# Decoder of 12 blocks on one core: weights packed by the host and fetched a layer ahead, closed form for one routing threshold, inverse roots on ScalarE in one attention

## The chip, the cores and the metric

The kernel runs on one NeuronCore of a Trainium2 chip. Its engines are PE (TensorE: matrix products and transposes), DVE (VectorE), ACT (ScalarE: activations from tables), POOL (GpSimd) and SP, which here only issues DMAs. The metric is the device time of one execution in microseconds (us); a number of several runs is their median.

## The reference, cut to what matters

The input is x [16, 256, 128], a context [16, 64, 128] and a mask; everything is float32. Four layers of three blocks follow each other, twelve blocks in all, each of the form x = x + block(layernorm(x)), one after the other:

```python
layer 0: attn (16 heads of 8, rope, causal), xattn (low-rank additions to the weights), ffn (10 experts, top 2 + 2 shared)
layer 1: attn (ternary weights, q and k normalised), xattn (16 heads of 64, masks), ffn (8 gated experts of 176, top 2)
layer 2: attn (16 heads of 64, one k and v), xattn (a router picks 64 of 256 tokens), ffn (8 gated experts of 256, top 2)
layer 3: attn (linear, elu + 1), xattn (16 heads of 64), ffn (8 experts of 512, relu, entmax weights)
```

Two pieces of it matter below. In layer 1's attention, q and k of each head (20 heads together, 8 numbers each) are divided by their root mean square:

```python
def rms_norm(x):
    return x * jax.lax.rsqrt(jnp.mean(x * x, axis=-1, keepdims=True) + eps)
```

In layer 3's mixture, the weights of 8 experts per token come from a threshold tau that is found by 25 halvings:

```python
def entmax_bisect(X, n_iter=25):               # alpha = 1.5
    Xs = X * 0.5
    tau_lo, dm = max(Xs) - 1.0, 1.0 - (1.0 / 8) ** 0.5
    for _ in range(n_iter):
        dm = dm * 0.5
        f_m = sum(maximum(Xs - (tau_lo + dm), 0.0) ** 2) - 1.0
        tau_lo = where(f_m * f_lo >= 0.0, tau_lo + dm, tau_lo)
    p = maximum(Xs - tau_m, 0.0) ** 2          # tau_m: the last tau_lo + dm tried
    return p / sum(p)
```

## The kernel before, in words

x stays on chip in the tile `X` from the first block to the last. The program is written for each engine by hand with semaphores, stage after stage: `start` (x, context, constants, and the normalised and turned context `ctxnT`), the twelve blocks in the order of `LAYERS`, `finish`. Every stage ends in a barrier of all engines (`end_stage`, lines 126 to 128).

Every block begins with `load_and_turn` (lines 131 to 180). It waits in `end_stage`. Then SP issues every second DMA of a list (line 140) and ACT the others (line 145); meanwhile POOL and DVE fill tiles with constants (lines 162 and 167). When all loads have arrived, PE turns weight matrices through the identity tile `ident` (line 155), since the weights lie in memory as output by input, and DVE copies the turned tiles (line 175). A function `extra` may follow on DVE. A second `end_stage` closes it. Nothing of a stage's weights is loaded before this point, and no stage's own work runs beside it. `turn_weights` (line 584) makes the lists of loads and turns for a matrix. `L0_attn` and `L1_attn` call `load_and_turn` a second time to turn the wide output weights, `start` does so for the normalised context.

`self_attention_small` (line 877) is the attention of `L0_attn` and `L1_attn`, a loop over pairs of batch entries (16 phases), software-pipelined: q, k and v of one entry are made while another's scores are. In `L1_attn` (`ternary`) the weights are first rounded to three levels on DVE (`ternary_weights`, line 1179). Then, for each entry, DVE squares q and k and sums (lines 1090 and 1091, `mean_squares`), POOL turns the 128x40 sums into inverse roots by one addition and four powers of 128x10 (lines 996 to 1001, `root`), two of them in each of its first two steps of a phase, and DVE multiplies q and k by them and by the gains (`rotate`). POOL also takes the inverse root of the layer norm (`Norm`, lines 213 and 214), behind those powers.

`mixture` is the block with experts. It goes through the 32 token tiles in four supers of eight (T = 8). For every chunk of 128 hidden units and half a super, PE multiplies up (lines 2447, 2450), ACT activates (line 2548), DVE multiplies by the expert's weight per token (`weigh`, line 2623), PE multiplies down (line 2469) `LAG` = 3 chunks later out of a ring of `RING` = 6 hidden tiles. So the order is written by hand, chunk by chunk. A super has M = 2N chunks (64 for the N = 32 of `L3_ffn`). While the chunks of one super run, the next super is prepared at fixed chunk positions: its norm, its turned tokens, its logits, and its routing. `Routing.dve` is a generator: between two chunks DVE runs one piece of it, up to the next `yield`. For the first super nothing runs beside it. For `L3_ffn` the generator is `entmax` (lines 2735 to 2766): 25 pieces of nine dependent DVE instructions, one per halving, on tiles of 128x64 (8 tokens of a partition by 8 experts) and 128x8. The routings of the other three mixtures compare all 8x8 pairs of experts in tiles of 128x512.

## Time and profile before

| what | value |
|---|---|
| median of 3 runs | 6606.08 us (6604.91 to 6615.39) |
| the profiled execution | 6605.78 us |
| its span (first to last instruction) | 6603.9 us |
| PE, DVE, ACT, POOL busy in it | 87%, 47%, 34%, 17% |
| mean granted TensorE clock | 0.919 of full speed |

The page gives shares over the whole span, which mixes stages with different limits. The rows of the section further down are shorter stretches of it. "Busy" is the time in which an engine executes; PEld is PE's loading of weights, which lies beside its products. PEclk is the clock that PE was granted, as a share of the full one.

### The profile page before, as it was taken

The numbers are of one execution on the slowest core, as the hardware profiler recorded it, in microseconds if no ns is written. First come the engines' busy times: TensorE is split into PE (matmuls) and PEld (weight loads), VectorE is DVE, ScalarE is ACT, GpSimd is POOL, SyncE is SP. The second block draws the span as 40 slices with busy tenths as digits, with TensorE's granted clock in tenths as the row PEclk, the third lists the DMA queues.
The fourth block names the chain that finished last, engine by engine and source line by source line (L and its number), as shares of the span: only waits on it lengthen the run. The fifth ranks groups of instructions, "written<-read, shape, count | busy, mean of one in ns | idle before, by whom it ended". The sixth has DMA issues, their size and how long they took to land. (4 is left out here: it accounts for less than half of the span.)

```text
span 6603.9 us, 76642 instructions
## 1 busy us (share of the span) xinstructions
PE 5732.4 (87%) x28507; PEld 3187.2 (48%) x28507; DVE 3112.6 (47%) x7189; ACT 2231.4 (34%) x3992; POOL 1100.8 (17%) x1534
## 2 busy tenths in 40 slices
PE   6998979997998899999979888877789769975999
PEld 3445644443454455555543355555534347762333
DVE  4663433333664544454435444446555433337653
ACT  2331124442332444444414344431133213322334
POOL 1220000001543233333310033330000000000000
PEclk8997879997998999999989899998889869997999
DMA  0000010000000000000000000000000000000000
GB/s 27 1 0 3 0 33 0 0 0 1 1 0 13 1 1 1 1 1 1 1 14 0 8 1 1 1 5 0 16 4 1 2 13 1 0 26 0 0 1 13
DMA packets 35536, 32.40 MB, mean 5 GB/s; under 512 B 9898, under 2 KB 28291, under 8 KB 34972
## 3 DMA queue, kind: packets, MB, share of 16 engines
q1 hardware_dynamic: 20346, 18.79, 1.0%
q10 hardware_dynamic: 14882, 9.48, 0.5%
q8 instruction: 196, 3.21, 0.2%
q14 instruction: 112, 0.92, 0.0%
HBM read 26.16 MB, written 2.10 MB: 4 GB/s over the span
## 5 line engine op out<-in xcount | busy, mean ns | idle before, releaser
L2469 PE MATMUL expert_sum<-hidden,w 128*128 128x512 f32 x1536 | 827.5, 622 | 32.2 <-DVE hidden L2623 31.8
L2623 DVE TENSOR_TENSOR hidden<-hidden,weight_wide 128x512 f32<-128x512 f32 (+1 forms) x736 | 508.0, 692 | 644.1 <-ACT hidden L2548 633.6
L2548 ACT ACTIVATE hidden<-hidden_up,b 128x512 f32<-128x512 f32 x576 | 395.9, 687 | 683.6 <-PE hidden_up L2450 683.5
L2450 PE MATMUL hidden_up<-tokens_T,w 128*128 128x512 f32 x1152 | 602.1, 605 | 0.0
L2469 PEld LDWEIGHTS expert_sum<-hidden,w 128*128 128x128 f32 x1536 | 269.5, 192 | 352.4 <-issue 247.6
L1648 ACT ACTIVATE probs_T<-scores_T 128x1024 f32<-128x1024 f32 (+1 forms) x256 | 236.0, 922 | 353.2 <-PE scores_T L1636 352.3
L2450 PEld LDWEIGHTS hidden_up<-tokens_T,w 128*128 128x128 f32 x1152 | 222.4, 195 | 275.1 <-issue 250.4
L794 ACT ACTIVATE probs_T<-scores_T 128x1536 f32<-128x1536 f32 x128 | 185.8, 1451 | 409.4 <-PE scores_T L776 409.4
L726 DVE TENSOR_REDUCE negmax<-work 128x4 f32<-128x1024 f32 (+1 forms) x192 | 233.2, 1219 | 155.0 <-PE work L717 154.8
L2615 DVE TENSOR_TENSOR hidden<-hidden_up,gate 128x512 f32<-128x512 f32 (+1 forms) x224 | 154.7, 690 | 307.8 <-ACT gate L2543 307.4
L1688 PE MATMUL values<-probs_T,V 128*64 128x256 f32 (+1 forms) x2048 | 251.7, 366 | 50.4 <-ACT attn_out_T L1717 48.6
L1670 POOL TENSOR_TENSOR probs_added<-probs_T 128x512 f32<-128x512 f32 x128 | 168.9, 1319 | 732.5 <-ACT probs_T L1648 704.2
L457 ACT ACTIVATE probs_T<-scores_T 128x512 f32<-128x512 f32 (+1 forms) x256 | 125.6, 491 | 480.9 <-PE scores_T L447 472.9
L776 PE MATMUL scores_T<-Q_slots,QK_T 32*128 32x512 f32 x768 | 287.7, 638 | 0.0
L1636 PE MATMUL scores_T<-QT,KT 64*128 64x256 f32 (+1 forms) x2048 | 257.1, 371 | 26.3 <-PEq L128 10.1
L2543 ACT ACTIVATE gate<-hidden_up 128x512 f32<-128x512 f32 (+1 forms) x224 | 133.8, 597 | 420.5 <-PE hidden_up L2447 420.4
L713 PE MATMUL work<-K_slots,QK_T 32*128 32x512 f32 x768 | 260.2, 690 | 4.0 <-DVE negmax L726 4.0
L447 PE MATMUL scores_T<-QT,KT 128*128 128x256 f32 x768 | 263.2, 432 | 0.0
L213 POOL TENSOR_SCALAR rstd<-mean_var 128x2 f32<-128x2 f32 (+1 forms) x136 | 30.3, 223 | 1396.2 <-DVE mean_var L198 1395.3
L1756 DVE TENSOR_TENSOR attn_out_T<-work,attn_out_T 128x1024 f32<-128x1024 f32 x64 | 78.4, 1225 | 383.7 <-PE work L1733 383.7
L1587 DVE TENSOR_REDUCE negmax<-work 128x2 f32<-128x640 f32 x256 | 199.1, 820 | 126.5 <-PE work L1558 126.5
L376 PE MATMUL work<-KT,QT 128*128 128x128 f32 (+1 forms) x768 | 220.4, 416 | 30.7 <-DVE negmax L400 30.7
(434 smaller groups left out, 10756.5 us busy)
## 6 DMA issues: line engine op xcount, KB each, us to landing
w<-L_ffn_W_dram SPq DMA_DIRECT2D x2, 2048.0 KB
out_dram<-X SPq DMA_DIRECT2D x1, 2048.0 KB, 8.7
sel_f<-c_sel_dram SPq DMA_DIRECT2D x1, 1024.0 KB
w<-L_ffn_sW_dram ACTq DMA_DIRECT2D x2, 512.0 KB
wq<-L_xattn_Wq_dram SPq DMA_DIRECT2D x2, 512.0 KB
wkv<-L_xattn_Wkv_dram ACTq DMA_DIRECT2D x1, 1024.0 KB
w_raw<-L_ffn_gate_up_proj_dram ACTq DMA_DIRECT2D x2, 512.0 KB
w_gate<-n_kernel_gating_EDF_dram SPq DMA_DIRECT2D x1, 1024.0 KB
```

Source lines behind the costliest of these rows:

```text
L376: last = nc.tensor.matmul(heads[:, i:i + run, :], self.QT[:, bi, self.qi(h), t * P:(t + 1) * P], self.KT[:, bi, self.ki(h):self.ki(h) + ru ...
L447: last = nc.tensor.matmul(out, keys, self.QT[:, bi, self.qi(h), q0:q0 + nq], start=False, stop=True)
L713: nc.tensor.matmul(bank[:, a * 512:(a + 1) * 512], self.QK[g, bi, 0, t * P:(t + 1) * P], self.Ks[g, j0:j0 + nj, 0:nk], start=True, stop=False)
L726: nc.vector.tensor_reduce(own, bank[:, :].rearrange("p (a j k) -> p a j k", a=2, k=nk), AX.X, ALU.max).then_inc(order.free(("rows", fi, u) ...
L776: return nc.tensor.matmul(m.st_bank[:, bank, :], self.QK[self.group(g), bi, 1, q0:q0 + P], self.Qs[self.group(g), bi, j:j + nj, q0:S], sta ...
L1636: last = nc.tensor.matmul(m.st_bank[:, a, c:c + nq], self.kt(bi, p, a, k0, P), self.QT[self.half(a), bi, p, q0:q0 + nq], start=not self.ct ...
L1648: nc.scalar.activation(self.PT[:, n % 3, :, 0:cols], m.st_bank[:, :, 0:cols], ACT.Exp, scale=self.scale).then_inc(m.sem.exp_done, 1)
L1688: last = nc.tensor.matmul(m.o_bank[self.half(a), q0:q0 + nq], self.V[:, bi, x, h * self.HD:(h + 1) * self.HD], self.PT[:, n % 3, a, c:c + ...
L2450: nc.tensor.matmul(m.up_banks[j % 4][0:x.rows, :], x.up, mine, start=True, stop=True).then_inc(sem.hidden_full, 1)
L2469: nc.tensor.matmul(m.y_banks[g % 2][:, :], x.down, hidden[0:x.rows, j % RING, :], start=c == 0 and down_bias is None, stop=c == N - 1).the ...
L2548: nc.scalar.activation(hidden[0:x.rows, j % RING, :], m.up_banks[j % 4][0:x.rows, :], x.act, bias=0.0 if x.bias is None else x.bias).then_ ...
L2623: nc.vector.tensor_tensor(own, own, wide[0:x.rows, n % 3, :], ALU.mult).then_inc(sem.scaled, 1)
```

## The change

The computed function is the same. Three parts.

**Loads.** The host packs all weights of a stage, already turned where the stage wants them turned, into one array [128, width] (`packed`). A class `Held` has the stage's tile, one DMA on SP's queue and a semaphore of its own. `begin` takes the place of `load_and_turn`: barrier, fills, optional turns, a wait of ACT, PE and DVE for the stage's tile, barrier. At the start of each layer SP issues the DMAs of its three stages in their order, ahead of the first stage's barrier (in layer 0 after `start`). The exception is `L1_ffn`, whose tile is allocated and fetched just before its own `begin`. Widths in float32 per partition, and megabytes:

| stage | width | MB | stage | width | MB |
|---|---|---|---|---|---|
| L0_attn | 640 | 0.33 | L2_attn | 2369 | 1.21 |
| L0_xattn | 1666 | 0.85 | L2_xattn | 1281 | 0.66 |
| L0_ffn | 10488 | 5.37 | L2_ffn | 6216 | 3.18 |
| L1_attn | 400 | 0.20 | L3_attn | 784 | 0.40 |
| L1_xattn | 4230 | 2.17 | L3_xattn | 5264 | 2.70 |
| L1_ffn | 4552 | 2.33 | L3_ffn | 8368 | 4.28 |

All turns of weights are gone but those of `L1_attn` (two of qkv, two of the output), whose rounding needs the weights unturned. The turned context comes from the host as well (`ctx_turned`, 0.5 MB); the eight turns of the normalised context stay. The host also lays out `L0_attn`'s output weights, so that its second `load_and_turn` is gone, and `L1_ffn`'s rests, so that its two memsets are. The product of `L0_xattn`'s low-rank parts, the masks of `L1_xattn` and all fills stay.

```diff
+class Held:
...
+    def __init__(self, m, ctx, stage):
+        nc = m.nc
+        self.fields, width = FIELDS[stage]
+        self.arrived = m.arrived[stage]
+        self.tile = ctx.enter_context(nc.sbuf_tensor(m.unique(stage + "_weights"), [P, width], F32))
+        self.m, self.stage, self.count = m, stage, 1
+        if stage == "L1_xattn":
+            self.mask = ctx.enter_context(nc.sbuf_tensor(m.unique("masks8"), [P, B * SC + B], U8))
+            self.count = 2
+
+    def fetch(self):
+
+        m, nc, stage = self.m, self.m.nc, self.stage
+        nc.sync.dma_start(self.tile[:, :], m.t[stage + "_weights"]).then_inc(self.arrived, 16)
+        if stage == "L1_xattn":
+            nc.sync.dma_start(self.mask[:, :], m.t["L1_xattn_masks"]).then_inc(self.arrived, 16)
+        return self
...
+def begin(m, held=None, turns=(), extra=None):
...
         @block.scalar
         def _(act):
-            for dst, src in loads[1::2]:
-                nc.scalar.dma_start(dst, src).then_inc(sem.loaded, 16)
-            act.wait_ge(sem.loaded, 16 * len(loads))
+            if held:
+                held.wait(act)
 
         @block.tensor
         def _(pe):
...
+        for first in range(0, len(LAYERS), 3):
+            with ExitStack() as layer:
+                held = {stage: Held(m, layer, stage) for stage in LAYERS[first:first + 3] if stage not in ALONE}
+                if first == 0:
+                    with narrow_banks(m):
+                        start(m, t)
+                for stage in held:
+                    held[stage].fetch()
+                for stage in LAYERS[first:first + 3]:
+                    banks = wide_banks if stage in WIDE else small_banks if stage in SMALL else \
+                        mixed_banks if stage in MIXED else narrow_banks
+                    with banks(m), ExitStack() as own:
+                        RUN[stage](m, held[stage] if stage in held else Held(m, own, stage).fetch())
```

**The threshold.** `entmax` compares each of the 8 scores with each other (8x8 pairs); for the set of scores at least as large as each one it works out the count, the mean and the rest of the variance, from which the threshold of the largest valid set follows. One inverse root is POOL's; two empty pieces stand between its order and its use.

```diff
                     pool.wait_ge(sem.stats_ready, s + 1)
                     link(nc.gpsimd.tensor_scalar(rstd[:, :], mv[:, :, 1], EPS, None, ALU.add))
                     nc.gpsimd.tensor_tensor(rstd[:, :], rstd[:, :], m.minus_half[:, 0:T], ALU.pow).then_inc(sem.rstd_ready, 1)
+                    routing.pool(pool, s)
...
+        link(nc.vector.tensor_reduce(one[:, :], logits[:, :, :], AX.X, ALU.max))
+        link(nc.vector.tensor_tensor(xs, logits[:, :, :], self.wide(one), ALU.subtract))
+        link(nc.vector.tensor_scalar(xs, xs, 0.5, -2.0, ALU.mult, ALU.max))
         yield
+        link(nc.vector.tensor_tensor(pairs, other, mine, ALU.is_ge))
+        yield
+        nc.vector.tensor_reduce(inv, pairs, AX.X, ALU.add)
+        link(nc.vector.tensor_tensor(least, pairs, other, ALU.mult))
+        link(nc.vector.reciprocal(inv, inv))
+        yield
+        nc.vector.tensor_tensor(pairs, least, other, ALU.mult)
+        link(nc.vector.tensor_reduce(mean, least, AX.X, ALU.add))
+        link(nc.vector.tensor_tensor(mean, mean, inv, ALU.mult))
+        yield
+        link(nc.vector.tensor_reduce(rest, pairs, AX.X, ALU.add))
+        link(nc.vector.tensor_scalar(rest, rest, -1.0, 1.0, ALU.mult, ALU.add))
+        nc.vector.tensor_tensor(t, mean, mean, ALU.mult)
+        link(nc.vector.tensor_tensor(rest, rest, inv, ALU.mult))
+        link(nc.vector.tensor_tensor(rest, rest, t, ALU.add))
+        yield
+        link(nc.vector.tensor_tensor(t, mean, xs, ALU.subtract))
+        link(nc.vector.tensor_tensor(t, t, t, ALU.mult))
+        link(nc.vector.tensor_tensor(fits, t, rest, ALU.is_le))
+        link(nc.vector.tensor_tensor(t, fits, mean, ALU.mult))
+        link(nc.vector.tensor_reduce(low[:, :], t, AX.X, ALU.min))
+        yield
+        link(nc.vector.tensor_tensor(t, t, self.wide(low), ALU.is_equal))
+        link(nc.vector.tensor_tensor(t, t, fits, ALU.mult))
+        link(nc.vector.tensor_tensor(t, t, rest, ALU.mult))
+        nc.vector.tensor_reduce(one[:, :], t, AX.X, ALU.max).then_inc(sem.ms_ready, 1)
+        yield
+        yield
+        dve.wait_ge(sem.rms_ready, s + 1)
+        link(nc.vector.tensor_tensor(one[:, :], one[:, :], root[:, :], ALU.mult))
+        link(nc.vector.tensor_tensor(low[:, :], low[:, :], one[:, :], ALU.subtract))
+        link(nc.vector.tensor_tensor(t, xs, self.wide(low), ALU.subtract))
         link(nc.vector.scalar_tensor_tensor(t, t, 0.0, t, ALU.max, ALU.mult))
...
+        link(nc.vector.tensor_reduce(one[:, :], t, AX.X, ALU.add))
+        yield
+        link(nc.vector.reciprocal(one[:, :], one[:, :]))
+        link(nc.vector.tensor_tensor(t, t, self.wide(one), ALU.mult))
         link(nc.vector.scalar_tensor_tensor(w, t, 1e-9, t, ALU.is_gt, ALU.mult))
...
+        pool.wait_ge(self.m.sem.ms_ready, s + 1)
+        self.m.nc.gpsimd.tensor_tensor(self.root[:, :], self.one[:, :], self.m.minus_half[:, 0:self.T], ALU.pow
+                                       ).then_inc(self.m.sem.rms_ready, 1)
```

**The roots of `L1_attn`.** POOL's `root` is gone. DVE scales the sums itself; ACT takes Ln and Exp of all 128x40 at once, behind its probabilities of the phase; DVE corrects the result by one Newton step of three instructions. A table set with both functions is loaded ahead of the loop.

```diff
+                    def inverse_root(ti):
+                        act.wait_ge(sem.ms_ready, ti + 1)
+                        link(nc.scalar.activation(log[:, :, :], ms[:, :, :], ACT.Ln))
+                        nc.scalar.activation(root[:, :, :], log[:, :, :], ACT.Exp, scale=-0.5).then_inc(sem.rms_ready, 1)
...
+                        if ph.tokens and ternary:
+                            inverse_root(ph.tokens.n)
...
-                        nc.vector.tensor_reduce(ms[:, :, :], rot[:, :, :, :], AX.X, ALU.add).then_inc(sem.ms_ready, 1)
+                        link(nc.vector.tensor_reduce(ms[:, :, :], rot[:, :, :, :], AX.X, ALU.add))
+                        nc.vector.tensor_scalar(ms[:, :, :], ms[:, :, :], 1.0 / HD, EPS32, ALU.mult, ALU.add
+                                                ).then_inc(sem.ms_ready, 1)
...
-                            dve.wait_ge(sem.rms_ready, 4 * (ph.tokens.n + 1))
-                            link(nc.vector.tensor_tensor(ms[:, :, 0:H], ms[:, :, 0:H],
+                            dve.wait_ge(sem.rms_ready, ph.tokens.n + 1)
+                            link(nc.vector.scalar_tensor_tensor(fix[:, :, :], root[:, :, :], -0.5, root[:, :, :],
+                                                                ALU.mult, ALU.mult))
+                            link(nc.vector.tensor_tensor(fix[:, :, :], fix[:, :, :], ms[:, :, :], ALU.mult))
+                            link(nc.vector.scalar_tensor_tensor(root[:, :, :], fix[:, :, :], 1.5, root[:, :, :],
+                                                                ALU.add, ALU.mult))
+                            link(nc.vector.tensor_tensor(root[:, :, 0:H], root[:, :, 0:H],
                                                          gain[:, :].unsqueeze(1).broadcast_to([P, QT, H]), ALU.mult))
-                            link(nc.vector.tensor_tensor(src, src, ms[:, :, :].unsqueeze(3).broadcast_to([P, QT, qk, HD]),
```

## Rows read from the trace of the kernel before

**Rows 1.** The page: busy time of each engine; all DMA packets.

```profile
PE 5732.4 (87%) x28507; PEld 3187.2 (48%) x28507; DVE 3112.6 (47%) x7189; ACT 2231.4 (34%) x3992; POOL 1100.8 (17%) x1534
...
DMA packets 35536, 32.40 MB, mean 5 GB/s; under 512 B 9898, under 2 KB 28291, under 8 KB 34972
```

**Rows 2.** Windows, columns in the first line: eight stage starts, the sum of twelve.

```profile
core 0: us, PE busy (x) PEld busy (x) DVE busy (x) ACT busy (x) POOL busy (x), PEclk, DMA share, GB/s
0.00:50.34 50.34, 7.31 (x21) 3.53 (x21) 13.85 (x58) 0.03 (x1) 8.39 (x18) 1.00 0.31 87
526.81:542.00 15.19, 4.61 (x16) 2.78 (x16) 4.06 (x15) 0.00 (x0) 1.64 (x5) 0.50 0.11 22
872.79:897.43 24.64, 0.32 (x1) 0.18 (x1) 1.00 (x6) 0.00 (x0) 0.00 (x0) 0.50 0.72 216
1578.02:1602.58 24.56, 1.40 (x4) 0.65 (x4) 12.13 (x51) 0.00 (x0) 5.58 (x9) 0.53 0.03 8
2130.82:2151.62 20.80, 0.00 (x0) 0.00 (x0) 3.68 (x8) 0.04 (x1) 3.23 (x10) 0.50 0.36 101
...
4776.86:4792.67 15.81, 0.00 (x0) 0.00 (x0) 0.00 (x1) 0.00 (x0) 0.00 (x0) 0.53 0.67 201
...
5396.05:5408.40 12.35, 0.00 (x0) 0.00 (x0) 1.19 (x3) 0.00 (x0) 3.14 (x5) 0.50 0.60 171
5907.40:5927.12 19.72, 0.31 (x1) 0.18 (x1) 0.20 (x3) 0.02 (x1) 0.00 (x0) 0.59 0.70 214
sum 254.08, PE 39.28 PEld 18.69 DVE 57.25 ACT 0.35 POOL 25.15; mean PE 3.27 PEld 1.56 DVE 4.77 ACT 0.03 POOL 2.10
```

**Rows 3.** Timeline (start, us, instruction, idle before it): POOL in `start`, SP in `L0_ffn`.

```profile
40.15 6.04 POOL L162 MEMSET V<- 128x5120 f32 x9 [8.91 <-POOLq L128]
...
874.32 1.39 SPq L140 DMA_DIRECT2D w<-L_ffn_W_dram  x2
...
875.75 13.78 SPq L140 DMA_DIRECT2D b_raw<-L_ffn_b_dram  x1
```

**Rows 4.** Windows: two stretches with loads alone, in `start` and `L0_ffn`.

```profile
3.21:17.73 14.52, 0.00 (x0) 0.00 (x0) 0.00 (x0) 0.00 (x0) 0.00 (x0) 1.00 1.00 283
875.38:892.83 17.45, 0.00 (x0) 0.00 (x0) 0.00 (x0) 0.00 (x0) 0.00 (x0) 0.50 1.01 304
```

**Rows 5.** Timeline: roots of `L1_attn`'s first entry; ACT's Ln in `L1_xattn`.

```profile
1609.93 7.70 POOL L1001 TENSOR_TENSOR ms<-ms,minus_half 128x10 f32<-128x10 f32 x4
...
1618.78 0.60 DVE L202 TENSOR_SCALAR xn<-X,mean_var,rstd 128x128 f32<-128x128 f32 x2 [8.57 <-POOL rstd L214]
...
2163.15 0.22 ACT L1986 ACTIVATE square_logs<-square_sums 128x16 f32<-128x16 f32 x1
```

**Rows 6.** Windows of `L3_ffn`: first routing; 32 chunks with routing, 32 without.

```profile
5945.10:5998.45 53.35, 0.00 (x0) 0.00 (x0) 45.12 (x240) 0.02 (x1) 0.00 (x0) 0.50 0.00 0
6206.90:6283.00 76.10, 65.36 (x143) 23.66 (x143) 58.98 (x232) 26.32 (x42) 0.00 (x0) 1.00 0.00 1
6500.20:6561.00 60.80, 60.80 (x143) 25.00 (x143) 22.77 (x33) 26.30 (x42) 0.00 (x0) 1.00 0.00 0
```

**Rows 7.** Groups of instructions by line and shape: busy us, mean ns | idle before.

```profile
L2685 DVE TENSOR_TENSOR pairs<-logits 128x512 f32<-128x512 f32 x4 | 2.7, 686 | 11.4 <-ACT logits L2519 11.4
...
L2508 POOL TENSOR_TENSOR token_rstd<-token_rstd,minus_half 128x8 f32<-128x8 f32 x16 | 27.0, 1685 | 1.3
```

**Rows 8.** Windows of loops: `L0_attn`, `L1_attn`, `L3_attn`.

```profile
100.00:526.00 426.00, 414.37 (x2730) 208.14 (x2728) 256.09 (x374) 154.62 (x252) 108.58 (x152) 0.99 0.00 1
1670.00:2130.00 460.00, 445.01 (x2824) 229.49 (x2820) 285.95 (x497) 162.31 (x320) 207.75 (x229) 0.92 0.00 1
...
5209.15:5396.05 186.90, 116.09 (x400) 75.76 (x400) 75.94 (x256) 32.47 (x56) 10.14 (x16) 0.66 0.00 0
```

**Rows 9.** ACT's table loads at two lines: duration ns, first and last start.

```profile
L1842 ACT ACT_TABLE_LOAD  x2: 1283/1283/1283, 2151.6 to 3767.1; - x2
...
L232 ACT ACT_TABLE_LOAD  x9: 1283/1283/1283, 50.3 to 5373.4; - x9
```

More of the change, by code:

```diff
@@ L167, in _ @@
                 nc.vector.memset(dst, value)
-            dve.wait_ge(sem.loaded, 16 * len(loads))
+            if held:
+                held.wait(dve)
             for n, (src, dst) in enumerate(turns):
@@ L906, in self_attention_small @@
             yms = sb("yms", [P, QT], F32)
-            loads.append((gain[:, :], rms_gain.partition_broadcast(P)))
-            ternary_weights(m, sb, loads, [(raw, width), (raw_out, D)])
-            loads = []
+            ternary_weights(m, sb, held, [(raw, width), (raw_out, D)])
         def widen(dve, link):
-            nc.vector.memset(wide_out[:, :, :], 0.0)
+            if ternary:
+                nc.vector.memset(wide_out[:, :, :], 0.0)
             link(nc.vector.memset(heads.shift[:, :], 0.0))
             heads.fill_shift()
-            for c in range(2):
+            for c in range(2 if ternary else 0):
                 nc.vector.tensor_copy(
@@ L918, in widen @@
                     raw_out[:, 0, :].rearrange("p (u i a e) -> p u i a e", u=2, a=2, e=HD)[:, :, :, c])
-        load_and_turn(m, loads, turns, extra=widen)
-        load_and_turn(m, [], [(wide_out[:, u, :], Wo[:, u, :]) for u in range(2)])
+        if ternary:
+            begin(m, None, turns, extra=widen)
+            begin(m, None, [(wide_out[:, u, :], Wo[:, u, :]) for u in range(2)])
+            nc.scalar.preload_act_table_set("natural_log_exp_and_others")
+        else:
+            begin(m, held, extra=widen)
         cos, sin = (m.rope_cos, m.rope_sin) if not ternary else (m.rope_cos, m.rope_sin_back)
@@ L1498, with L2_xattn, L3_xattn, prepare @@
+def L2_xattn(m, held):
+    def prepare(sb, w):
+        w.q, w.k, w.v, w.o = (held[x] for x in ("q", "k", "v", "o"))
+    cross_attention(m, 8, held, prepare, step=4, table=held["factors"], router=True)
+def L3_xattn(m, held):
+    def prepare(sb, w):
+        w.q, w.k, w.v, w.o = (held[x] for x in ("q", "k", "v", "o"))
+        w.bq, w.bk, w.bv, w.bo = (held["b" + x] for x in "qkvo")
+        begin(m, held)
+    cross_attention(m, 64, held, prepare, step=2)
 class Wide:
@@ L2096, in wide_attention, with L1_xattn @@
     wide_pipeline(m, emit)
-def L1_xattn(m, t):
+def L1_xattn(m, held):
     nc = m.nc
@@ L2213, in L3_attn @@
         nc.gpsimd.memset(v1[:, :, :, D:D + 1], 1.0)
[L2214 to L2215 removed]
+        begin(m, held)
         with nc.Fori(0, GROUPS) as g:
@@ L2838, in L1_ffn @@
+        mixture(m, chunks, routing, down_bias=b2, router=rW, router_bias=rb, fixed=(1.0 / SH,) * SH)
+def L1_ffn(m, held):
+    E = 8
+    with ExitStack() as ctx:
+        G, U, W2 = (held[x] for x in ("gate", "up", "down"))
+        Gr, Ur, W2r = (held[x] for x in ("gate_rest", "up_rest", "down_rest"))
+        routing = Routing(m, ctx, "top of softmax", held["lower"])
+        begin(m, held)
         chunks = []
         for p in range(E // 2):
-            chunks += [Chunk(GU[:, 1, e, :], W2[:, e, :], ACT.Silu, gate=GU[:, 0, e, :], pick=e) for e in (2 * p, 2 * p + 1)]
@@ L2862, in L2_ffn @@
+            chunks.append(Chunk(Ur[:, p, :], W2r[:, p, :], ACT.Silu, gate=Gr[:, p, :], pick=E + p))
+        mixture(m, chunks, routing, router=held["router"])
+def L2_ffn(m, held):
+    E, C = 8, 2
+    with ExitStack() as ctx:
+        Wg, Wu, W2 = (held[x] for x in ("gate", "up", "down"))
+        routing = Routing(m, ctx, "softmax of top of softmax", held["lower"])
+        begin(m, held)
         chunks = [Chunk(Wu[:, e, c * P:(c + 1) * P], W2[:, e, c, :], ACT.Silu, gate=Wg[:, e, c * P:(c + 1) * P], pick=e)
```

479 lines of the change are left out of this document (187 added, 292 removed).

## The prediction

> **What bounds the kernel now.** I read the page first. PE is busy 87% of the span, DVE 47%, ACT 34%, POOL 17% [rows 1]: inside the loops PE sets the pace, and work of the other engines that moves there is worth nothing unless PE waits for it. The remaining 13% are what to look for, so next I cut the trace at the last X add of each stage and the first BATCH_NORM_STATS of the next, one stretch for each of the twelve starts (eight of them and the sum of all in [rows 2]). They sum to 254.08 us, with PE busy 39.28 and DVE 57.25: a twenty-fifth of the program in which nearly everything waits, in `L0_ffn`, `L2_ffn` and `L3_ffn` with the DMA engines at 0.67 to 0.72 busy and hardly another. The timeline inside them names what ends each wait [rows 3]: loads, and POOL's fills. Last I read the two other places the edit touches: `L3_ffn`'s routing [rows 6] and the inverse roots of `L1_attn` [rows 5].
>
> All durations are of one execution, 6605.78 us: span 6603.9 and 1.9 around it. Its distance to the median of 6606.08 is 0.3 us, so nothing is corrected.
>
> **Part 1, loads ahead.** What stays of a start without load or turn: X add to the first instruction of the block takes 874.32 − 872.79 = 1.5 us [rows 2, 3]; behind the block one more barrier and the first statistics, for which I take 1.6 (an estimate from the same barrier). So 3.1 us, and to it what still stands in the block:
> - `L2_ffn` 3.1, `L3_ffn` 3.2: nothing but this (their loads run a whole layer ahead, over 500 us, against 8 to 10 us of transfer). `L0_ffn` 4.4: DVE's fills and copies, busy 1.00 [rows 2], now alone.
> - Stages whose fills remain: `L0_xattn` 8.25 (POOL 1.64, then the product of the low-rank parts, for which I take 3.5 of DVE's 4.06), `L2_xattn` 4.8 (the same fill), `L3_xattn` 6.35 (POOL 3.14), `L1_xattn` 7.0 (POOL 3.23, then a fifth of DVE's 3.68 that waits for it) [rows 2].
> - Stages that come first in their layer are fetched right before their own barrier, so their load stays exposed, as does that of `L1_ffn`, whose tile isn't held. Rate: 304 GB/s over the load of `L0_ffn` [rows 4]; about 1.0 us from issue to flow. `L1_ffn`: 2.33 MB / 304 = 7.7, + 1.0 + 3.1 = 11.8. `L2_attn`: 1.21 MB: 4.0 + 1.0 + 3.1 = 8.1. `L3_attn`: 0.4 MB: 1.3 + 1.0 + 3.0 = 5.3. `L1_attn`: of 24.56 us, DVE's ternary rounding and turned copies are busy 12.13 [rows 2] and stay in their order; only the scattered loads get shorter: 23.6.
> - The start of the program: x, contexts and constants now come with 0.5 MB more, at 283 GB/s + 1.8 us (I take 1.4, part lies beside x) [rows 4]; eight turns of contexts go (−3.7). POOL's memset of V, 6.04 us from 40.15 on [rows 3], then begins at 37.9 and ends at 43.9, and the second turning stage behind it is gone: 45.7.
>
> After: 45.7 + 8.25 + 4.4 + 23.6 + 7.0 + 11.8 + 8.1 + 4.8 + 3.1 + 5.3 + 6.35 + 3.2 = 131.6. Gain 254.1 − 131.6 = **122.5 us**. The seven transfers that now flow beside computing move 19 MB at DMA engines that are else idle (5 GB/s over the program [rows 1]); SP issues them and nothing else inside the loops waits for SP. I put that at nothing, between 0 and the price of rival A.
>
> Of the load that stays exposed: 2.33 MB in rows of 18 KB flowed at 304 GB/s if they go as the big ones did [rows 4]. The Trainium skill, "DMA: Bandwidth & Descriptors", section "Bandwidth", has 341 GB/s for a 1 MB transfer and 425 for 16 MB; by that the transfer of `L1_ffn` would be an estimated 6 to 6.5 us, some 1.5 less. The rows here are below the page's rate, and they are what I use.
>
> **Part 2, the threshold in closed form.** Two places. (a) The first super's routing is exposed: 53.35 us with PE at 0.00 and 240 DVE instructions [rows 6], 0.222 us each. After: six operations on 128x512 pairs at 0.70 (686 ns for one such [rows 7]) are 4.2; about 26 on 128x64 or 128x8, at the 0.222 above and 0.26 for the larger, are 6.3; a reciprocal, which I take at two of these, 0.5; POOL's power 128x8 1.68 [rows 7] and two handovers 0.2. Sum 12.9. Gain **40.4 us**. (b) The other three supers route beside the previous super's chunks: 32 chunks take 76.10 us with routing and 60.80 without (the last super), with the clock full in both [rows 6]. PE is the bound at 60.80 (busy 60.80); with routing DVE is busy 58.98 of 76.10, and each of 25 steps puts nine dependent instructions, about 2.0 us, in front of the weighing that PE's down products wait for. A chunk of PE is 60.80 / 32 = 1.90; DVE's own is 22.77 / 32 = 0.71; 0.71 + 2.0 = 2.7 is more than 1.9 for 25 chunks, which gives 20, and less what the ring of finished chunks absorbs the 15.3 seen. After, ten steps, of which the heaviest hold two pair operations or five small ones, up to 2.0 with gaps; four such steps run DVE at most 4 × (2.7 − 1.9) = 3 us behind, and the ring of LAG 3 holds 3 × 1.9 = 5.7. So nothing is left of the 15.3: gain 3 × 15.3 = **45.9 us** less an estimated 0.3. From both sides: the residual is 0 to 2 us a super. Between the two empty steps POOL's 1.68 us is waited for by DVE: its producer is 2 × 1.9 us away, so it costs nothing; without the empty steps it would be 1.7.
>
> **Part 3, roots by ScalarE in `L1_attn`.** Before, POOL's chain is four powers, 7.70 us, and the second entry's normalised tile comes at 1618.78 behind 8.57 us of DVE idle [rows 5]. After: one Ln, one Exp on 128x40 (0.22 to 0.3 each; 0.22 for such a Ln on 128x16 [rows 5]), three small corrections 0.25 each; POOL is free for the normaliser's own root. The first of them comes 7.4 us earlier. Gain **7.4 us**, once, since later passes of the loop are overlapped. In the steady phases PE is busy 445.01 of 460.00 us [rows 8], POOL's roots beside it; DVE 285.95 of 460, so 16 × 0.8 us more there is hidden; ACT 162.31 of 460, so two more operations are too. I put the steady part at 0, from −15 (all of PE's idle time of that stretch) to +13 (all of DVE's 16 × 0.8 late).
>
> Sum: 122.5 + 7.4 + 40.4 + 45.6 = 215.9; 6605.8 − 215.9 = **6390 us**, of which 6388 are span. With the stall of the loads gone the next thing late in each start is the fill or barrier named above; inside, PE.
>
> **Rivals.**
> A. *SP stands still behind its own big fetches.* SP's next issue behind the large ones took 13.78 us in `L0_ffn` [rows 3]. If the three fetches of a layer are issued in a row and SP is held until the earlier ones are nearly through, SP comes late to the barrier of the layer's first stage. For: that row. Against: it followed loads cut into short rows, here each partition is one long row. Price: up to 14 us in layer 0 (6.55 MB), and at the same 2.1 us a MB 5 in layer 1, 11 in layer 2 (5.1 MB) and 15 in layer 3 (7.4 MB), less 3 that lie beside the exposed load: +42, 6432. Chance 11%.
> B. *The inverse roots change ACT's table twice a pass.* The trace has nine loads of 1283 ns at line 232 [rows 9], eight of them in `L3_attn`, one for each pass of its loop. In `L1_attn` the probabilities' Exp and the roots' Ln then alternate: 16 passes × 2 × 1.28 = 41 us, exposed at worst: 6431. Against: a set that holds both is loaded ahead of the loop. Chance 5%. The Trainium skill, "ScalarE activation tables: per-element evaluation and per-set limits", section "Table sets in the compiler and the runtime", says that the back end places the loads per block by the longest run; by that a set with both functions serves the whole loop, and the trace agrees: `L1_xattn` and `L2_attn`, which name it ahead at line 1842, load it twice in all [rows 9].
> C. *Clock given back in `L1_attn`.* From 1670 to 2130 its granted clock is 0.92, in `L0_attn`'s like stretch 0.99; and POOL is busy 207.75 against 108.58 [rows 8]. If POOL's roots leave PE idle long enough for the clock to fall, the dips go: 460 × 0.07 = −32: 6358. Chance 9%. Against: each pass ends in a barrier, which stays.
> D. *Slower: the borders of the passes fall to the lower clock in both small attentions, as in `L3_attn`*, whose 186.90 us run at 0.66 [rows 8]. Place: the barrier between passes, now with ACT's chain at its end. 426 us at 0.99 and 460 at 0.92 are 845 us of full clock; at 0.66 they take 1280 instead of 886, +394: 6784. It outweighs the gain once the mean of the two stretches is below 845 / (886 + 216) = 0.77. Nothing in `L0_attn`'s loop changes, so 2%.
> E. *The starts keep half of their time*, because something that the trace doesn't name (the sequencers' own time at the head of a new block) lay hidden beside the loads: half of part 1 is 61 us: 6451. Against: in `L2_ffn`'s start the DMA engines are busy 0.67 of 15.81 us, which leaves 5.2 for all else [rows 2]. Chance 3%.
>
> **How the numbers follow.** Forecast 70%, A 11, C 9, B 5, E 3, D 2. The range takes C's end and A's and B's: 6356 to 6432, which leaves under 2 in 10 outside. A measurement of this kernel tells 0.2%, 13 us, from no change; every case but D is beyond it: faster 0.97, same 0.01, slower 0.02.
>
> **What would show it.** Right: `L2_ffn`'s and `L3_ffn`'s starts at 3 to 4 us, `L1_ffn`'s near 12; the first routing 13 us and the four supers of `L3_ffn` all at 61 per 32 chunks; the second tile of `L1_attn` 7 us earlier. Wrong: SP's issues as the last arrival at a layer's first barrier (A); table loads inside the loop (B); a granted clock in `L1_attn` off 0.92 (C, D); starts that keep 10 us or more with no DMA in flight (E).

## The result, and the profile after

| | before | changed |
|---|---|---|
| median | 6605.49 us (4 runs) | 6400.07 us (6398.21 to 6413.36, 4 runs) |
| ratio | | 0.9691, 95% interval 0.9674 to 0.9707 |
| span of the profiled execution | 6603.9 us | 6397.5 us |

The forecast was 6390 (6356 to 6432), its span 6388. The page of the changed kernel, busy times and packets:

```profile
span 6397.5 us, 75368 instructions
...
PE 5694.2 (89%) x28420; PEld 3178.5 (50%) x28420; DVE 2969.5 (46%) x6329; ACT 2236.9 (35%) x4023; POOL 979.0 (15%) x1458
...
DMA packets 9689, 34.55 MB, mean 5 GB/s; under 512 B 1052, under 2 KB 6684, under 8 KB 8372
```

There are 7% more bytes than before, in about a quarter of the packets [rows 1]. The starts of the stages, cut at the same two instructions as [rows 2]:

```profile
core 0: us, PE busy (x) PEld busy (x) DVE busy (x) ACT busy (x) POOL busy (x), PEclk, DMA share, GB/s
0.00:46.66 46.66, 2.73 (x8) 1.39 (x8) 12.91 (x43) 0.04 (x1) 8.38 (x18) 1.00 0.54 176
523.06:531.48 8.42, 2.04 (x8) 1.78 (x8) 2.08 (x8) 0.00 (x0) 1.63 (x5) 0.50 0.00 0
862.29:866.28 3.99, 0.00 (x0) 0.00 (x0) 0.80 (x4) 0.00 (x0) 0.00 (x0) 0.52 0.00 2
1543.81:1569.70 25.89, 1.40 (x4) 0.65 (x4) 15.50 (x51) 0.03 (x1) 5.57 (x9) 0.52 0.26 97
2100.16:2108.99 8.83, 0.00 (x0) 0.00 (x0) 3.67 (x8) 0.04 (x1) 5.07 (x10) 0.50 0.00 0
3334.99:3345.92 10.93, 0.00 (x0) 0.00 (x0) 0.00 (x1) 0.00 (x0) 0.00 (x0) 0.60 0.58 213
3687.83:3695.78 7.95, 0.00 (x0) 0.00 (x0) 0.77 (x3) 0.03 (x1) 1.42 (x9) 0.55 0.82 317
4354.50:4359.23 4.73, 0.00 (x0) 0.00 (x0) 1.66 (x4) 0.00 (x0) 1.63 (x5) 0.50 0.01 2
4701.58:4705.18 3.60, 0.00 (x0) 0.00 (x0) 0.00 (x1) 0.00 (x0) 0.00 (x0) 0.61 0.00 0
5115.21:5120.46 5.25, 0.00 (x0) 0.00 (x0) 0.01 (x2) 0.22 (x1) 0.10 (x1) 0.84 0.70 253
5307.71:5313.97 6.26, 0.00 (x0) 0.00 (x0) 1.19 (x3) 0.00 (x0) 3.13 (x5) 0.50 0.00 0
5811.29:5814.65 3.36, 0.00 (x0) 0.00 (x0) 0.00 (x0) 0.00 (x0) 0.00 (x0) 1.00 0.00 0
sum 135.87, PE 6.18 PEld 3.81 DVE 38.58 ACT 0.36 POOL 26.95; mean PE 0.51 PEld 0.32 DVE 3.22 ACT 0.03 POOL 2.25
```

Read the last column first: where it is 0 to 2, no load is waited for any more; where it is 97 and up, the stage is the first of its layer, or `L1_ffn`. The starts gave 254.08 − 135.87 = 118.2 us. The rest of the program, by the stretches between these starts:

| stretch | before | changed | gain |
|---|---|---|---|
| twelve starts | 254.1 | 135.9 | 118.2 |
| `L1_attn` without its start | 528.2 | 530.5 | −2.2 |
| `L3_ffn` without its start | 676.8 | 582.8 | 93.9 |
| the ten other stages | 5144.8 | 5148.3 | −3.5 |
| span | 6603.9 | 6397.5 | 206.4 |

`L3_ffn`: the exposed routing of the first super, then half a super (32 chunks) with a routing beside it, then the last 32 chunks whose routing is done, in windows of the changed kernel:

```profile
5832.60:5845.20 12.60, 0.00 (x0) 0.00 (x0) 9.83 (x33) 0.03 (x1) 1.64 (x1) 0.50 0.00 1
...
6017.80:6080.05 62.25, 62.25 (x145) 25.58 (x144) 32.31 (x70) 26.27 (x41) 2.01 (x1) 0.98 0.00 1
6214.35:6277.35 63.00, 62.42 (x160) 25.87 (x159) 22.75 (x33) 28.21 (x44) 0.00 (x0) 1.00 0.00 0
```

Against 53.35 and 76.10 in [rows 6]: 240 instructions have become 33 and one on POOL, and the half super with routing is as short as one without. (The last two windows go from one X add to the next; the like stretch before was 77.5.)

`L1_attn`: timeline of the second entry's preparation in the changed kernel (start, us, instruction, idle before it):

```profile
1576.91 0.24 ACT L1025 ACTIVATE ms_log<-ms 128x40 f32<-128x40 f32 x1 [1.30 <-DVE ms L1103]
1577.18 0.24 ACT L1026 ACTIVATE inverse_roots<-ms_log 128x40 f32<-128x40 f32 x1
...
1578.69 0.60 DVE L232 TENSOR_SCALAR xn<-X,mean_var,rstd 128x128 f32<-128x128 f32 x2 [1.15 <-POOL rstd L244]
```

The normalised tile comes 1578.69 − 1569.70 = 9.0 us into the stage; before it was 1618.78 − 1602.58 = 16.2 [rows 5]. That is the 7 us of the forecast, and the stage is none the shorter for it. Where they went is below.

### The profile page after: what moved, and what is told of

Read it like the earlier page. It is cut to its first block and busy times, and to the rows that moved or that the text cites. A ratio compares the mean times of both kernels' runs of the same rounds, so it can differ in the third digit from the quotient of the medians.

```text
span 6397.5 us, 75368 instructions
## 1 busy us (share of the span) xinstructions
PE 5694.2 (89%) x28420; PEld 3178.5 (50%) x28420; DVE 2969.5 (46%) x6329; ACT 2236.9 (35%) x4023; POOL 979.0 (15%) x1458
## 5 line engine op out<-in xcount | busy, mean ns | idle before, releaser
L2417 PE MATMUL expert_sum<-hidden,L_ffn_weights 128*128 128x512 f32 (+1 forms) x1600 | 856.7, 619 | 0.0
L2497 ACT ACTIVATE hidden<-hidden_up,L_ffn_weights 128x512 f32<-128x512 f32 x576 | 395.9, 687 | 630.3 <-PE hidden_up L2398 630.2
L2398 PE MATMUL hidden_up<-tokens_T,L_ffn_weights 128*128 128x512 f32 x1152 | 598.4, 602 | 0.0
L2417 PEld LDWEIGHTS expert_sum<-hidden,L_ffn_weights 128*128 128x128 f32 (+1 forms) x1600 | 281.8, 191 | 309.2 <-issue 276.7
L2398 PEld LDWEIGHTS hidden_up<-tokens_T,L_ffn_weights 128*128 128x128 f32 x1152 | 221.4, 194 | 273.5 <-issue 246.0
```

Of the source, the lines that this page charges most:

```text
L2398: nc.tensor.matmul(m.up_banks[j % 4][0:x.rows, :], x.up, mine, start=True, stop=True).then_inc(sem.hidden_full, 1)
L2417: nc.tensor.matmul(m.y_banks[g % 2][:, :], x.down, hidden[0:x.rows, j % RING, :], start=c == 0 and down_bias is None, stop=c == N - 1).the ...
L2497: nc.scalar.activation(hidden[0:x.rows, j % RING, :], m.up_banks[j % 4][0:x.rows, :], x.act, bias=0.0 if x.bias is None else x.bias).then_ ...
```

## The experiments

Each is an edit of the changed kernel. Every row of the table has five runs, and its ratio is to nine runs of the kernel before on the same chip, so that the ratios compare where the medians of two chips do not. Three further edits ran once each (6401.5, 6406.1 and 6406.3 us), all within the spread of the changed kernel; of them only a start or a stage of the trace is read.

| run | median, us | ratio to before (95%) | starts, sum |
|---|---|---|---|
| changed, again | 6409.0 | 0.9689 (0.9667 to 0.9712) | 135.8 |
| changed, third time | 6411.6 | 0.9700 (0.9676 to 0.9725) | 135.3 |
| roots on POOL | 6414.0 | 0.9688 (0.9669 to 0.9708) | 136.9 |
| 25 halvings | 6486.6 | 0.9800 (0.9783 to 0.9817) | 135.8 |
| nothing ahead | 6455.0 | 0.9749 (0.9730 to 0.9767) | 181.8 |
| unread products, first form | 6448.8 | 0.9748 (0.9730 to 0.9765) | 193.2 |
| short starts | 6388.8 | 0.9661 (0.9639 to 0.9682) | 126.0 |
| short starts, again | 6381.2 | 0.9652 (0.9635 to 0.9668) | 126.5 |
| short starts, unread products | 6399.0 | 0.9676 (0.9655 to 0.9696) | 127.8 |

**The changed kernel again.**

> The changed kernel once more, so that the others of this series stand beside it. If the clock's dips in layer 1's attention fall differently from run to run, its time spreads over some 10 us and its median stays near 6400; if they are fixed by the program, each pass of that loop is as long as in the first trace (five long ones of 30 to 39 us, the others 26.9).

Five runs from 6400 to 6431, and the sum of the starts within 0.1 us of the first trace's. In `L1_attn` the same five passes of the loop are long, the 4th 42.0 us instead of 38.8, and the stage took 533.6 us for 530.5. Most of the spread lies elsewhere, and it is the clock: `L0_attn`, in which nothing changed, took 476.40 us in the first trace and 498.28 in this one, 14 of these 22 us in its first pass (83.3 and 97.4). Windows of the stage, first the changed kernel, then its second trace:

```profile
46.66:523.06 476.40, 453.79 (x2848) 222.40 (x2848) 277.96 (x416) 165.90 (x273) 111.64 (x160) 0.95 0.02 7
```

```profile
46.35:544.63 498.28, 473.31 (x2848) 231.30 (x2848) 277.35 (x416) 165.94 (x273) 111.29 (x160) 0.92 0.02 7
```

The same instructions, PE busy 20 us longer at 0.92 of the clock instead of 0.95. So beside a stage's length I compare its length times the granted clock, which is the time that it would take at full clock if PE were busy all through, and its passes at full speed. Where PE idles at the lower clock, the product counts a microsecond of waiting as half a one.

**Roots on POOL again in `L1_attn`.**

```diff
+                            if ph.tokens and ternary and s < 2:
+                                root(ph.tokens.n, 2 * s)
+                                root(ph.tokens.n, 2 * s + 1)
...
-                        if ph.tokens and ternary:
-                            inverse_root(ph.tokens.n)
```

> The changed kernel with the inverse roots of layer 1's attention on POOL again (four powers an entry), all else as changed. The prediction's step: the first pass of the loop starts 7.4 us later, the full-speed passes take 27.0 instead of 26.9, the program is 7 us slower. Rival (what the traces suggest): the first pass is 5 to 6 us later, but the passes that dip to the lower clock fall as before the change, and the stage takes 528 instead of 530 us, the program 6398 to 6402.

The ratio is the changed kernel's. Windows of the stage without its start, in the kernel before, the changed one (with two passes of its loop) and this one:

```profile
1602.58:2130.82 528.24, 490.44 (x2976) 248.18 (x2976) 313.54 (x560) 175.60 (x353) 238.24 (x256) 0.87 0.00 1
```

```profile
1699.77:1726.92 27.15, 26.30 (x181) 13.51 (x180) 20.44 (x39) 10.84 (x24) 6.84 (x11) 1.00 0.01 2
...
1726.92:1765.72 38.80, 37.71 (x194) 18.38 (x195) 20.59 (x40) 11.71 (x25) 6.93 (x11) 0.74 0.00 1
...
1569.70:2100.16 530.46, 498.57 (x2976) 251.14 (x2976) 326.30 (x624) 181.66 (x385) 109.65 (x176) 0.86 0.00 1
```

```profile
1578.31:2122.20 543.89, 505.96 (x2976) 253.61 (x2976) 312.76 (x560) 175.71 (x353) 237.73 (x256) 0.84 0.00 1
```

POOL's work falls by half (238 to 110) and PE's time does not. A pass at full clock is 27.2 us in all three. Length times clock, from unrounded shares, is 458.7 before, 458.0 here and 454.7 with ACT's roots, and 454.5 in both repeats of the changed kernel. So ACT's roots are worth 3 to 4 us of full clock, once, ahead of the loop. The granted clock is 0.50 over that whole stretch, so this is some 6 us of its time. The stage took 543.89 us here, neither of the two lengths expected, and the medians of the two kernels can't tell 7 us. What the length shows instead is which passes fall to the lower clock, and for how long (38.8 us for the one above; a pass behind a barrier that kept the full clock took 29.4 in another trace). In every trace of this stage it is two to five of the fourteen long passes, mostly the 4th, 8th and 12th, which stand behind a barrier of the loop (it has one every four passes); of the others the 10th fell before the change, the 13th and 14th in the changed kernel, the 14th here.

**The 25 halvings again** (`entmax` and its tiles as before the change).

> The changed kernel with the 25 halvings of the last mixture again. The prediction's step: exposed first routing 53.4 us instead of 12.5 (+40.9) and 15.3 in each of three supers (+45.9), together +86.8: 6487. Rival: the longer idle of PE in the first routing also costs a few us of lower clock behind it: +94: 6494.

`L3_ffn` without its start, changed kernel and this one:

```profile
5814.65:6397.50 582.85, 537.50 (x1360) 237.22 (x1360) 238.34 (x504) 223.49 (x352) 16.62 (x12) 0.93 0.01 4
```

```profile
5834.65:6509.50 674.85, 558.53 (x1360) 236.49 (x1360) 374.24 (x1336) 223.68 (x352) 8.68 (x8) 0.90 0.01 4
```

92.0 us in the stage; in the medians 77.6 against the changed kernel on the same chip, whose runs spread over 30. The stage is the better witness: 40.8 us of exposed routing (the 53.35 of before came back), 46 for three supers, and 5 of clock. These 5 don't decide for the rival. In the third trace of the changed kernel the stage took longer with the same instructions:

```profile
5822.62:6409.80 587.18, 543.09 (x1360) 239.38 (x1360) 238.47 (x504) 223.76 (x352) 16.89 (x12) 0.93 0.01 4
```

Against that one the halvings cost 87.7 us, the 86.8 of the prediction's step. Both outcomes lie within what the clock does to this stage.

**Nothing ahead.** `ALONE = LAYERS`: each tile is fetched just before its own `begin`.

> The changed kernel with every stage's packed tile allocated and fetched just before its own begin, as that of layer 1's mixture is: it keeps the host's packing and turning and gives up the fetching ahead. Worked out from 304 GB/s and 1 us a start, less what the fills cover: L0_xattn +2, L0_ffn +17, L1_xattn +4, L2_xattn +2, L2_ffn +12, L3_xattn +7, L3_ffn +15, less 1 for each of three layer starts where SP no longer issues three DMAs: +56: 6456. So fetching ahead would be about half of the 118 us that the starts gained, and turning and packing by the host the other half. Rival: if a single packed DMA flows clearly faster than the loads before (400 GB/s), +40: 6440.

The starts' sum, and the stretch in which the 5.37 MB of `L0_ffn` flow:

```profile
sum 181.84, PE 6.17 PEld 3.81 DVE 36.85 ACT 0.36 POOL 25.10; mean PE 0.51 PEld 0.32 DVE 3.07 ACT 0.03 POOL 2.09
...
878.50:892.80 14.30, 0.00 (x0) 0.00 (x0) 0.00 (x0) 0.00 (x0) 0.00 (x0) 0.50 0.92 373
```

181.8 − 135.9 = 46 us come from fetching ahead, as in the medians (6455.0 against 6409.0 on the same chip), the other 72 of 118 from what the host does: no turns, no second turning stage, and one DMA of long rows, at 373 GB/s where the same bytes flowed at 304 [rows 4]. The 56 expected used 304 GB/s, and the rival's 40 is nearer to the 46; the median met 6456 only because the changed kernel itself stood at 6409 on this chip, not at 6400.

**The long memset.** In `L1_attn` alone, V is set in 16 pieces:

```diff
-        m.pool_fills.append((self.V[:, :, :, :, :], 0.0))
+            for bi in range(NB):
+                for t in range(QT):
+                    for g in range(4):
+                        m.pool_fills.append((self.V[:, bi, t, g, :], 0.0))
```

> The changed kernel with POOL's one memset of V (128x5120, 4.37 us) cut into 16 of 128x320 in layer 1's attention alone. Theory: the long memset holds DVE's first CAST (4.05 us where the like one later takes 0.23), so that stage's start, which I forecast at 23.6 and which took 25.9, gets 3 us shorter: 22.5 to 23. Rival: the CAST waits for the weights, whose semaphore the trace shows late; then it stays at 25.9.

The start took 23.23 instead of 25.89, a little outside the 22.5 to 23 expected. Timelines of it, in the changed kernel and then here:

```profile
1545.02 0.33 SPq L147 DMA_DIRECT2D L_attn_weights<-L_attn_weights_dram  x1
1545.41 0.42 SPq L147 DMA_DIRECT2D L_xattn_weights<-L_xattn_weights_dram  x1
1545.88 0.42 SPq L149 DMA_DIRECT2D masks<-L_xattn_masks_dram  x1
1547.00 6.03 POOL L191 MEMSET V<- 128x5120 f32 x9 [312.71 <-POOLq L128]
1547.40 4.04 DVE L1219 CAST wb<-L_attn_weights 128x128 bf16<-128x128 f32 x1 [3.59 <-DMA L_attn_weights<-L_attn_weights_dram]
```

```profile
1550.69 1.63 POOL L191 MEMSET V<- 128x320 f32 x4 [314.08 <-POOLq L128]
1551.16 0.39 DVE L1225 CAST wb<-L_attn_weights 128x128 bf16<-128x128 f32 x1 [3.67 <-DMA L_attn_weights<-L_attn_weights_dram]
```

A CAST of 0.39 us took 4.04, and ended with POOL's first memset, 4.36 us long. The Trainium skill, "SBUF — State Buffer", section "Who interferes with whom", says that a copy or cast on VectorE in a two-port mode and GpSimd share a pair of ports which the first to start holds for its whole instruction. By that rule the CAST ends with the memset; the trace agrees, and a shorter memset shortens the wait. Cut in pieces, POOL's fills are busy 7.17 us instead of 5.57, and the start is shorter all the same.

**SP's issues behind the barrier.** Only the first stage's tile of a layer is fetched ahead of its barrier, the others inside `begin`.

> The changed kernel in which SP issues only the first stage's fetch ahead of a layer's first barrier and the other two (or the two of a stage and its masks) behind it. Theory (rival A in small): three issues of 0.33 to 0.43 us stand between SP and the barrier, so the starts of L1_attn, L2_attn and L3_attn get 0.8 to 1.3 us shorter each, that of the program 0.8. Rival: another engine is last at the barrier, and nothing changes.

The program's start took 45.2 instead of 46.2 to 46.7, `L1_attn`'s 25.0 instead of 25.9; `L2_attn`'s (8.3 instead of 7.8 to 8.0) and `L3_attn`'s (5.3 instead of 5.2 to 5.4) no less, since there the load itself, and not SP, comes last. So rival A is real at 1 us where the load itself isn't what comes last, and not at 14: SP's issues behind big packed fetches take 0.33 to 0.43 us each.

**No empty pieces** around POOL's root.

> The changed kernel without the two empty pieces between the order for POOL's root and its use in the last mixture's threshold. The prediction's side remark has it 1.7 us slower in each of three supers (5 in all); rival: the ring of finished chunks covers 1.7 us as it covers the rest, and the groups of chunks stay at 61.1, 62.2 and 73.2 us.

Length times clock of `L3_ffn`'s first five half supers rose from 365.6 to 368.4: 0.9 us a super, between the prediction's 1.7 and the rival's 0. The three traces of the changed kernel have 365.2 to 365.6; of this edit there is only one.

**Unread products.** PE multiplies the identity tile by the turned context where it would idle.

```diff
+def keep_busy(m, bank, n):
+    for _ in range(n):
+        m.nc.tensor.matmul(bank[:, 0:512], m.ident[:, :], m.ctxT[:, 0:512], start=True, stop=True)
```

> The changed kernel plus matrix products on PE whose results nobody reads (128x512 each), in the idle time of every stage's start: 1 to 15 of them while the stage's tile and fills are waited for, 4 (mixtures 9) behind the second barrier while the first norm is worked out, 6 to 12 during the first routing of a mixture, 4 at the head of each of the 8 passes of L3_attn. Theory: the lower clock in a stage's first 15 to 35 us and in L3_attn (17 of every 24 us) follows from PE's idle time at these borders; with it filled the clock stays up, L3_attn takes 187 - 8 x 8 = 120 to 150 us and the other starts give 3 to 15 us each: 6250 to 6340 in all. Rival: the clock falls for another reason or the remaining 1 to 2 us of idle at each barrier suffice; then the time is 6400 to 6420, the dummies costing what they delay.

Neither came out. The time rose by some 40 us, since the products stood behind the second barrier and ahead of the next block, whose entry PE then reached late: the start of `L0_ffn` became 15.97 us. In `L3_attn` they stand inside the passes. Windows of it, changed kernel and then this one:

```profile
5120.46:5307.71 187.25, 116.34 (x400) 74.83 (x400) 75.90 (x256) 32.47 (x56) 10.12 (x16) 0.65 0.08 32
```

```profile
5139.77:5327.41 187.64, 143.47 (x472) 83.08 (x472) 75.82 (x256) 32.47 (x56) 10.14 (x16) 0.80 0.07 28
```

The granted clock rose from 0.65 to 0.80 and the time did not move. That is not because the clock is worth nothing here: two things cancel. In the changed kernel a pass's first transposes begin 3.9 us after its statistics, as soon as the normalised tile is there (5190.19 and 5194.11 in the fourth pass). Here PE is still at the products. The fourth pass of this run, and then the stretch from its first transposes to its last X add, in the changed kernel and in this one:

```profile
5212.63 6.38 PE L173 MATMUL work<-ctxT,ident 128*128 128x512 f32 x8 [1.82 <-PEq L128]
5212.76 0.87 DVE L239 BATCH_NORM_STATS2 norm_stats<-X 128x6 f32 x4 [1.49 <-PEq L128]
...
5218.84 0.60 PE L268 MATMUL work<-ident,xn 128*128 128x128 f32 x4
```

```profile
5194.11:5212.46 18.35, 14.80 (x50) 9.48 (x50) 7.13 (x20) 2.80 (x6) 0.00 (x0) 0.69 0.00 0
```

```profile
5218.84:5234.60 15.76, 11.44 (x51) 7.52 (x49) 7.11 (x20) 2.80 (x6) 0.00 (x0) 0.91 0.00 0
```

The transposes came 2.2 us later, and what follows them was 2.6 us shorter at 0.91 of the clock than at 0.69. Over the eight passes the delays sum to 16.6 us and the gains to 16.2. So the lower clock costs this stage some 2 us a pass, and these products paid as much to raise it. Products that end before the tile comes were not tried.

**Short starts,** the version that the starts pointed to: the pieces above; `L1_attn`'s tile fetched in layer 0, `L2_attn`'s beside `L1_ffn` into the tile that `L1_xattn` has done with, `L3_attn`'s in layer 2, the rest inside earlier starts.

```diff
+                m.later["L1_ffn"] = [new(wide, "L2_attn", held["L1_xattn"].tile[:, 0:FIELDS["L2_attn"][1]])]
+                run("L1_ffn")
```

> The changed kernel with what the starts showed taken together: the memset of V in 16 pieces in layer 1's attention; only the program's first tile and that of L1_ffn are fetched ahead of their own barrier, all other fetches are issued inside an earlier start (L1_attn's in layer 0, L2_attn's beside L1_ffn into the tile that L1_xattn no longer needs, L3_attn's in layer 2). Theory: starts of L1_attn 21.6 instead of 25.9, L2_attn 5 instead of 8, L3_attn 4 instead of 5.3, the program's 45.2 instead of 46.5: sum 126 instead of 135.8, so 10 us faster than the changed kernel. Rival: the starts get shorter and the granted clock of the first loop passes takes it back, so that the median is within 4 us of the changed kernel's.

> The changed kernel beside the version above, on the same chip: 6400 to 6410, with starts of 135.8 us in sum, and layer 0's attention between 476 and 498 us as the clock falls.

> The version with short starts once more, beside the one with the products: 6381 to 6404, median near 6389.

The changed kernel came out at 6411.6, with `L0_attn` at 476.5 us. The short starts' second series has its median at the lower edge of what was expected.

Windows of the starts of the program, `L1_attn`, `L2_attn` and `L3_attn`, and the sum of all twelve:

```profile
0.00:45.60 45.60, 2.73 (x8) 1.38 (x8) 12.29 (x42) 0.04 (x1) 8.38 (x18) 1.00 0.51 156
...
1557.60:1579.05 21.45, 1.40 (x4) 0.65 (x4) 12.69 (x52) 0.04 (x1) 7.16 (x24) 0.52 0.29 108
...
3683.90:3688.75 4.85, 0.00 (x0) 0.00 (x0) 1.02 (x3) 0.04 (x1) 1.74 (x9) 0.63 0.46 157
...
5104.63:5108.34 3.71, 0.00 (x0) 0.00 (x0) 0.00 (x2) 0.22 (x1) 0.10 (x1) 0.56 0.38 91
...
sum 126.03, PE 6.17 PEld 3.81 DVE 35.40 ACT 0.37 POOL 28.86; mean PE 0.51 PEld 0.32 DVE 2.95 ACT 0.03 POOL 2.40
```

126.0, as expected to 0.1 us. The medians, 6388.8 and 6381.2, are below those of both kernels; on the same chip 6388.8 stands against 6411.6 of the changed one, 23 us. Some 9 of these are in the starts, the rest can't be told from the clock's spread, and the intervals of the two ratios overlap a little.

**Unread products inside the stages,** on top of the short starts.

> The last version (short starts) with the unread products where they can't hold a barrier up: up to 14 while a stage's tile is waited for, 8 in each mixture's own program ahead of its first transposes and 6 to 11 behind its first logits, 4 at the head of the two small attentions; none behind the barriers, none in L3_attn. Theory (the clock follows PE's idle time and its lower level costs time): starts within 2 us of 126 in sum, first groups of the mixtures and first passes of layer 1's attention faster, 10 to 40 us less than the version without. Rival (what the last series suggests): the clock is higher, and the time within 5 us, since these first stretches wait for DVE, ACT and POOL.

Starts 127.8, median 6399.0 against 6381.2 of the short starts on the same chip: not faster, and further off than the rival's 5 us, though in this trace `L0_attn` alone took 497.5 us for 476.5. By length and length times clock, `L3_ffn`'s first half super is 125.7 and 110.4 us where short starts alone had 126.5 and 100.9, the first pass of `L1_attn` 100.8 and 75.5 against 98.1 and 70.8. Only `L1_ffn` gained clearly, 3.6 us. So the higher clock did not bring the 10 to 40 us. The rival's reason, that these stretches wait for DVE, ACT and POOL, is not shown by it, for the products again came in the way: PE's first transposes began 8.5 us into `L3_ffn` instead of 6.6 and 5.0 us into `L1_attn` instead of 2.6. In `L1_ffn`, the stage that gained, they were only 0.3 us late.

## Why the prediction was right, and where its sum was off

The mechanism held in all three parts; the span came out at 6397.5 for 6388. By terms, the starts gave 4.3 us less than forecast, the threshold 7.9 more, the roots 9.6 less and the other stages 3.5 less, which is 9.5 in all. That the sum came so near is in part luck: the 7.9 are mostly the clock's doing, and they stand against 17.4 the other way. By its steps:

- **Starts**, forecast 131.6, measured 135.9. Ten of twelve are within 1.0 us. `L1_attn` was to fall to 23.6 and rose to 25.9: I gave nothing for the CAST that now runs into POOL's memset (before, the load was slower, and the CAST began 0.7 us before that memset ended). `L1_xattn` took 8.8 for 7.0, and the run without fetching ahead shows why. In the changed kernel nothing holds DVE back, and its work falls on POOL's nine short memsets; in that run DVE waits for the load and begins when they are done. POOL's lines, changed kernel and then that run:

```profile
2102.27 3.73 POOL L191 MEMSET ones_at<- 128x512 f32 x9 [2.76 <-POOLq L128]
```

```profile
2123.71 1.88 POOL L191 MEMSET ones_at<- 128x512 f32 x9 [3.03 <-POOLq L128]
```

  It is the same wait the other way round: eight of the nine memsets take 0.11 us alone; beside DVE five of them take 0.28 to 0.66 and end just behind its instructions. Their 1.85 us are the start's 1.8. The program's start was 1.0 longer than forecast; with SP's two further issues behind the barrier it was 1.0 to 1.5 shorter again, so they were the missing term there. `L1_ffn`'s was 0.9 shorter, since its load flows at 340 GB/s and not at 304:

```profile
3338.00:3344.00 6.00, 0.00 (x0) 0.00 (x0) 0.00 (x0) 0.00 (x0) 0.00 (x0) 0.50 0.80 340
```

  Here the 341 GB/s for a 1 MB transfer of the Trainium skill, "DMA: Bandwidth & Descriptors", section "Bandwidth", which the prediction set aside, was the better figure.

  Two figures of the prediction are off without changing a term: at 304 GB/s `L2_ffn` and `L3_ffn` take 10 to 14 us to load, not 8 to 10, and the 13.78 us of rival A followed 5.3 MB and not 6.55, which by its own reckoning is 52 us for the program and not 42.
- **Threshold**, forecast 40.4 + 45.6 = 86.0. The exposed routing took 12.6 (forecast 12.9), the three supers gave 46. The stage gained 93.9: the other 7 are clock, 4.3 of them in the fourth half super, which has no routing and went from 77.5 to 73.2 us. In the third trace of the changed kernel that one took 76.7 and the stage 587.18, so that the gain would be 89.6; between 3 and 7 us of clock are left that the prediction had no term for.
- **Roots**, forecast 7.4 once, and 0 in the loop. The tile came 7.2 us earlier; by the third entry's transposes 5.8 were left (43.9 us into the stage before, 38.1 after). At the 0.50 granted there these are 2.9 us of full clock, most of the 3 to 4 found for the stage. The stage's time rose by 2.2 all the same, because five passes fell to the lower clock instead of four. The term was some 1.6 us too large, and smaller than the noise of its own stage.
- **The ten other stages**, forecast 0, cost 3.5 us net, in the main clock again: `L0_ffn` gained 3.1 and `L2_attn` lost 2.6, while their lengths times clock changed by 1.5 and 0.4.
- **Rivals.** A happened at 1 us and not at 42. B did not: the table is loaded once ahead of `L1_attn`'s loop, and none inside. C did not happen: the clock in `L1_attn` is 0.86 for 0.87 with POOL's work halved, so POOL's roots were not what made the passes fall. The reason against C was wrong: a barrier stands at the end of every fourth pass, not of each, and it is there that most of the falls lie. D did not happen (0.95 and 0.86). E did not: starts without a load and without a long fill take 3.4 to 4.7 us.

```profile
L931 ACT ACT_TABLE_LOAD  x1: 1283/1283/1283, 1569.7 to 1569.7; - x1
```

(The one load at that line, ahead of `L1_attn`'s loop.)

Open: what decides which passes of a loop fall to the lower clock, and for how long. Equal kernels differ in it by 22 us in `L0_attn`.

## What to carry to other kernels

Cut the trace at stage borders and ask of each what arrives last: here 4% of the time held 118 of the 206 us, and ten of twelve starts could be forecast to 1 us from the rows of their fills. When a load that hid a fill is gone, look for what the fill now meets: a long memset on POOL held a DVE cast until it ended, and DVE's work held POOL's short ones. Judge a change of a few us in a stage by its passes at full clock, since the same kernel's stages differ by 20 us from execution to execution. And when an edit leaves a time as it was, look at both halves of the stretch before calling the cause worthless: what it delayed may have cost what it gained.

## What the runs showed of the hardware that was not expected

- One packed DMA of 5.37 MB in long rows flowed at 373 GB/s, the same bytes in several DMAs of shorter rows at 304 [rows 4].
- A DVE copy of 128x64 took 3.01 us beside POOL's memset in the program's start as well; 2.8 us more than the same copy before the change (0.23). The wait goes both ways: in `L1_xattn` nine POOL memsets took 3.73 us together beside DVE's work and 1.88 without.
- A granted clock of 0.65 and one of 0.80 gave the same 187 us in `L3_attn`, and yet the lower one costs: from its first transposes to its last X add the fourth pass took 15.76 us at 0.91 and 18.35 at 0.69. In `L0_attn` a mean of 0.92 instead of 0.95 cost 22 us. The span's mean clock says little about either.
- The granted clock can be missing from a record. With only the first tile fetched ahead of the barrier, `L0_attn` shows 1.00 in its first 88 us, but the matmuls with 512 columns between 60 and 90 us have a median of 1217 ns; in the changed kernel it is 1174 at a shown 0.50, and 588 at full clock between 230 and 260 us. The first entry of that trace's clock record stands at 99 us, and what is shown ahead of it is no measurement.
